# The values' group behind the exponentials' score pair instead of between the two score pairs

### Which function is being tuned?

```python
qm = jnp.einsum('bhsd,dr->bhsr', q, M_U)
km = jnp.einsum('rd,bhtd->bhrt', M_V, k)
attn = jnp.einsum('bhsr,bhrt->bhst', qm, km) * scale
attn = jax.nn.softmax(attn, axis=-1)
out = jnp.einsum('bhst,bhtd->bhsd', attn, v)
```

### Which lines change?

The values' group of a round is issued behind the round's B pair where it was issued behind its A pair (and so ahead of an H tile that stands between the two). Rounds that have no A pair had it behind B already. No instruction, wait or buffer is changed otherwise.

```diff
                         if g == 2 and b >= 1 and k < 2:
                             first_experts(b - 1, k)
-                    last = kind == ("A" if ("A", k) in tiles else "B")
+                    last = kind == "B"
                     if pending is not None and last and k < 2:
                         pv_parts(*pending, (PV_LAST[k],))
                     if last and k in PV_AT:
```

### Where does the old version spend its time?

How to read it: one execution, slowest core, us unless ns; L and a number is a source line. 1 busy time by engine, 2 the same in 40 slices (tenths; PEclk the granted TensorE clock), 3 DMA queues, 4 the chain that set the end, 5 groups by cost and what they waited for, 6 DMA issues and landing times.

```text
span 3136.9 us, 47537 instructions
## 1 busy us (share of the span) xinstructions
PE 2624.6 (84%) x16017; PEld 1439.8 (46%) x16017; DVE 1920.0 (61%) x3756; ACT 1758.7 (56%) x2707; POOL 1192.5 (38%) x1528
## 2 busy tenths in 40 slices
PE   5867988989888889889898889898889988898713
PEld 3534444544444544444444445445444444454412
DVE  3325676666667676666667676767666676765222
ACT  1113666757566666657575666666565756565613
POOL 2162135251716253442516161534434260606061
PEclk9676999999999999999999999999999999998857
DMA  6425234243343433443433434333433233332112
GB/s 173 121 79 117 61 53 111 59 116 68 70 115 71 113 75 103 74 117 65 113 67 82 102 72 114 75 103 75 115 74 105 66 90 85 92 71 69 37 55 66
DMA packets 379464, 273.59 MB, mean 87 GB/s; under 512 B 211712, under 2 KB 359376, under 8 KB 379232
## 3 DMA queue, kind: packets, MB, share of 16 engines
q1 hardware_dynamic: 331934, 214.55, 28.7%
q0 software_dynamic: 46400, 55.54, 7.0%
q10 hardware_dynamic: 898, 0.47, 0.1%
HBM read 154.42 MB, written 114.74 MB: 86 GB/s over the span
## 4 chain that ended last, share of the span: by engine, by line
PE 44%; POOL 13%; DVE 12%; issue 12%; ACT 9%; DMA 8%; SPq 2%; ACTq 0%; POOLq 0%; DVEq 0%
PE ps L1488 41%; POOL parts L799 7%; ACT big L1025 5%; DVE negm L1238 5%; DMA parts<-ys_scratch,dest 2%; DMA ys_scratch<-parts 2%; DMA h_scratch<-h0t 2%; ACT xTs L1041 1%; PE ps L1748 1%; ACT h1s L1047 1%; POOL xs_scratch L791 1%; DVE hh L1395 1%; DVE hh L1393 1%; PE ps L1779 1%; PE ps L1670 1%
## 5 line engine op out<-in xcount | busy, mean ns | idle before, releaser
L1238 DVE TENSOR_REDUCE negm<-ps 125x1 f32<-125x750 f32 x1152 | 1072.4, 935 | 684.2 <-PE ps L1488 678.2
L1025 ACT ACTIVATE big<-ps 125x750 f32<-125x750 f32 x1152 | 902.5, 793 | 516.7 <-PE ps L1488 511.0
L1488 PE MATMUL ps<-ks,qs 96*125 96x375 bf16 x2304 | 609.1, 348 | 91.7 <-issue 31.0
L1488 PE MATMUL ps<-qs,ks 99*125 99x375 bf16 x2304 | 609.8, 347 | 44.7 <-ACT big L1025 15.3
L1488 PE MATMUL ps<-big,V 125*32 125x375 f32 x4608 | 490.8, 498 | 0.1
L1488 PEld LDWEIGHTS ps<-qs,ks 99*125 99x125 bf16 x2304 | 266.5, 139 | 425.2 <-issue 210.3
L1488 PEld LDWEIGHTS ps<-ks,qs 96*125 96x125 bf16 x2304 | 282.1, 142 | 274.1 <-ACT big L1025 70.3
L1047 ACT ACTIVATE h1s<-ps,wsc 128x768 f32<-128x768 f32 (+2 forms) x208 | 182.1, 876 | 343.1 <-PE ps L1488 343.1
L693 POOL TENSOR_TENSOR h0t<-h0t,onrm 125x384 f32<-125x384 f32 x48 | 47.8, 996 | 850.1 <-DVE onrm L1269 850.1
L799 POOL DMA_INDIRECT parts<-ys_scratch,dest x192 | 236.4, 1231 | 294.0 <-DMA ys_scratch<-parts 240.2
L791 POOL DMA_INDIRECT xs_scratch<-hx,dest x192 | 251.8, 1312 | 95.7 <-DVE share L1327 48.2
(11 more groups left out here) (225 smaller groups left out, 3796.1 us busy)
## 6 DMA issues: line engine op xcount, KB each, us to landing
hx<-xs_scratch SPq DMA_DIRECT2D x48, 768.0 KB, 7.3
ys_scratch<-parts SPq DMA_DIRECT2D x144, 192.0 KB, 1.9
qs<-qk_scratch SPq DMA_DIRECT2D x288, 93.8 KB, 3.9
ks<-qk_scratch SPq DMA_DIRECT2D x288, 93.8 KB, 4.5
qk_scratch<-parts SPq DMA_DIRECT2D x32, 562.5 KB, 8.5
h_scratch<-h0t SPq DMA_DIRECT2D x16, 562.5 KB
hn<-h_scratch SPq DMA_DIRECT2D x16, 562.5 KB
h0t<-h_scratch SPq DMA_DIRECT2D x16, 562.5 KB
```

The source lines that it names most:

```text
L1025: nc.scalar.activation(halves(probs[:, i % 2, h, :]), slot(s, TP), ACT.Exp).then_inc(exp_done, 1)
L1238: V_.tensor_reduce(negm[:, n:n + 1], slot(s, TP), axis=AX.XY, op=MAX, negate=True).then_inc(max_done, 1)
L1488: return nc.tensor.matmul(o, l, r, start=start, stop=stop)
```

### What were the times without the change?

| | |
|---|---|
| time, median of three | 3147.49 us |
| the profiled execution | 3138.65 us, span 3136.9 us |
| TensorE matmuls busy | 2624.6 us (84%) |
| VectorE busy | 1920.0 us (61%) |
| ScalarE busy | 1758.7 us (56%) |
| chain that ended last, by engine | PE 44%, POOL 13%, DVE 12%, issue 12%, ACT 9%, DMA 8% |

### What happened to the run time?

Slower: a run takes 1.1% more time than it did.

| | before | after |
|---|---|---|
| time, median | 3150.16 us (4 runs, 3145.82 to 3159.88) | 3185.02 us (4 runs, 3178.62 to 3186.50) |
| profiled execution | 3138.65 us, span 3136.9 us | 3186.50 us, span 3184.7 us |
| mean granted TensorE clock in it | 0.930 | 0.921 |

The ratio is 1.0109, with a 95% interval from 1.0074 to 1.0143: the change costs about 34 us, where 5 us were forecast.

The account below looks back on a forecast made before the run. The prediction took TensorE to bound the attention rounds, so only its waits could change. It summed -22 us of gain, +9 us in projection sections and +18 us in others to +5 us: 3152 us, range 3130 to 3175.

Parts of the forecast that it names:

- slower: Whole kernel's time: slower 0.42, against faster by over 0.2% 0.33 and within 0.2% 0.25.
- The bound: Attention rounds, 150 to 3000 us: TensorE bounds them, waiting only 95.1 us on row maxima and 64.9 us on exponentials.
- the sum: Whole kernel: -22 us gain, +9 us in projection sections, +18 us in other sections, +5 us in all.
- The loss through uncovered maxima: Some 30 non-projection sections: three times, 1.7 us lost against about 1.1 us of waits newly covered; 18 us lost.
- What could be won: TensorE's waits, 150 to 3000 us: 95.1 us on maxima and 64.9 us on exponentials are what order can win.
- The gain in projection rounds: Some 15 projection sections: tiles stop waiting for exponentials; three rounds of about 0.35 us, four of 0.1 us, 22 us.
- The 9 us to be given back in round 8: Projection sections, about once each (k = 8): 0.57 us idle behind an uncovered maxima pair, 15 times, 9 us lost.
- The way to the other side: Where maxima are late anyway, the loss is already paid; only gain and covered waits remain, some 20 us: 3127 us.

### Why was the prediction wrong, and what the time is made of?

The prediction was 3152 us, in a range from 3130 to 3175; measured were 3185.02 us, 1.09% over before (0.74 to 1.43%). It gave "slower" 0.42, the likeliest of the three.

A word on terms: for each of sixteen rows the kernel runs three sections of 24 rounds. A round has two score pairs, A for the maxima (read by VectorE) and B for the exponentials (read by ScalarE); every second round has a values' group too. The pairs and the tiles of other work take three PSUM buffers in turn. The first section's other work is mostly the experts and their gate, the second's ends with the projections of a later row, the third's is the experts again.

**What causes the loss.** Some 27 of the 34 us hang on round 18 of the first of each row's three sections: about 10 us of waits and 17 us of half clock. With the values' group put back between the two score pairs in that round alone, the kernel took 3157.57 us instead of 3185.02; with it moved in that round alone, 3167.84 us against 3147.80. In that round the group had covered the wait for the maxima of round 17. Uncovered, the second score pair waits 0.70 us behind two idle stretches of 0.51 and 0.21 us, and in nine of sixteen rows the granted clock falls to half within that wait or right behind it, for some 3.4 us of mostly dense matmuls. The other rounds cost each first section a further 1.24 us, about 20 us in all, against some 12 us won in the projection rounds. With that group restored, the first sections' sum falls from 861.1 to 836.4 us in the profiles, and no row has the drop there.

**The bound was right, the list of what bounds was short.** TensorE does set the pace of the rounds, and its waits on readers are what an order can win. But the sum held waits only, and TensorE's clock was not a term of it, although the page before showed slices below full clock. That term, put at nothing, is the largest step missed: 17 of the 45 us by which the first sections grew are matmuls at half rate. The others are a gain 10 us too high and a loss 11 us too low, both below. That idle time can draw stretches at half clock was shown by leaving every group in place and making that one score pair wait: half clock appeared in four rows in the same rounds, where the kernel before had none, with TensorE idle 0.98 us ahead of it. That kernel's time, 3154.09 us against 3150.08, was not clear of noise. The Trainium skill says in "TensorE: Matmul & The Clock Gate", section "A second HAM failure mode: psum-queue depth-cycling", that short idle times between groups of matmuls which cycle through PSUM buffers can make the clock swing between half and full; the traces agree: TensorE was busy 3.44 of the 5 us ahead of the drop, in gaps of at most 0.70 us, and kept the full clock where it was busy 4.14 and 4.17. What decides it in one row is open: in another row of the same kernel it was busy 3.45 of the 5 us, with the same gaps, and kept the full clock.

**The loss through uncovered maxima was sized 11 us too low and put in the wrong place.** The mechanism was right: three buffers in turn, so what stands three places behind a maxima pair waits when nothing long stands between. The prediction spread a net 0.6 us over each of some thirty expert sections, 18 us. It measured 1.84 us in each first section, about 29 us. In the third ones waits on maxima did rise, by 15.4 us in sum, but those on exponentials fell by 11.8 us and those on the experts' turned rows by 19.3 us, and their last twelve rounds even got 0.2 us shorter: nothing was lost there. Counting rounds over two different schedules as one average hid the round that mattered.

**What could be won was read too high.** The prediction named 95.1 us of waits on maxima as what an order can win. 48.4 us of them were thirteen waits that stand behind gathered rows, so an order that makes TensorE earlier wins nothing from them: with the groups moved in the second and third sections alone, the first score pair B of a second section came 0.9 us sooner, and its round 2 took 1.1 us more.

**The gain in projection rounds was sized too high.** The prediction took three rounds of 0.35 us and four of 0.1 us, 22 us in all. The wait for the exponential did go, but the last twelve rounds of a second section went from 28.27 to 27.50 us, 0.77 us, or some 12 us for fifteen sections; of seven rounds only three gained, by 0.3, 0.2 and 0.2 us. The rounds in which the exponential also needs the values' group itself won little or nothing, as forecast. The 9 us to be given back in round 8 of these sections were about right. Moving the groups of the second and third sections alone gave a ratio of 0.9993 (0.9956 to 1.0030): no gain that can be measured.

**What the sum could not contain: what a late TensorE meets.** A first section that ends late pushes, in ten rows, a VectorE product into a GpSimd operation of 1.66 us, and 0.55 us become about 1.7; in three more rows the operation behind the product is caught, and 0.26 us become 2.45. ScalarE, waiting for it at its tanh, delays the copy behind it, and TensorE stood 2.2 to 2.8 us at the first round of the second section, 31.8 us in all. All waits for that copy grew from 14.3 to 67.9 us. Little of it stayed, because two rounds later the kernel before had waited 3.38 us behind gathered rows, and rounds 0 to 2 together took 1.4 us less than before. The second sections' sum hardly changed, 938.3 and 936.8 us.

**The way to the other side** (only the gain left, 3127 us) supposed that the maxima were late anyway. In round 18 of the first sections they were not: its second score pair had no wait before and 0.70 us after.

**What stays open.** The parts do not add up. Moving the group in the first sections alone cost 57 us, in the others alone nothing that can be measured, in all of them 34 us. In the first of these, second sections with an unchanged order took 14 us more in the profile, with 129.7 us at half clock against 102.4. The order's own waits repeat from row to row within a few hundredths of a microsecond; where the clock falls does not, and the kernel before itself ranged from 3128.70 to 3168.94 us over 25 runs. What is left with round 18 put back, 9 us (3 to 15), was not settled: three more groups put back shortened the first sections by a further 10 us in the profile and did not lower the time.

### What carries over to other kernels?

A group of matmuls with no reader of its own is cover: before moving it, list for each place which reader it hides there, schedule by schedule, and price the place where a dense stretch follows. Where TensorE is near its bound, an idle gap costs its length and perhaps the clock behind it, so look at the granted clock around a new gap, and test it by adding the bare wait. Time a section against the same section with a count that both kernels share; it shows in one table where a change of order acts, and where other engines' own timing takes the loss back.

### What did the runs show of the hardware?

- TensorE's granted clock fell from 1.00 to 0.52 (from 2.4 GHz to 1.2) behind 5 us in which it was busy 3.44 us and no single gap was over 0.70 us; with 4.14 us of 5 busy it stayed at 1.00. It also stayed there in another row of the same profile with 3.45 us of 5 busy and the same gaps. Each such drop in rounds 18 and 19 cost about 1.65 us.
- VectorE's product of 125 x 384 with two operands in SBUF took 0.55 us alone and, after the change, 1.66 to 1.94 us when it met GpSimd's operation of 125 x 768 (up to 2.98 us with round 18 alone moved); in ten rows of the profile after it ended 0.42 to 0.43 us behind the end of GpSimd's, wherever it had begun. The Trainium skill, "SBUF — State Buffer", section "Terms", describes a pair of SBUF ports that VectorE and GpSimd hold in turn, each for a whole instruction, the other blocked meanwhile; that the product's end hangs on the end of GpSimd's operation, and not on its own start, agrees.
- A wait put into a place does not add its drops to the total: with B of round 18 made to wait, the first sections took 22.6 us more and the other two 17 us less, and the mean granted clock was 0.933, against 0.930 before.
